# The causal mask of the first attention on VectorE, four heads at once, with new order tables

### Which function is being tuned?

```python
scores = jnp.einsum('bqhd,bkhd->bhqk', q, k) / np.sqrt(HEAD_DIM).astype(np.float32)
scores = jnp.tanh(scores.astype(jnp.float32) / CAP) * CAP          # 16 heads of 8, CAP = 50
causal = jnp.tril(jnp.ones((S, S), dtype=bool))                    # S = 256
scores = jnp.where(causal[None, None], scores, -jnp.inf)
probs = jax.nn.softmax(scores, axis=-1)
y = jnp.einsum('bhqk,bkhd->bqhd', probs, v).reshape(B, S, N_HEADS * HEAD_DIM)
```

### Which lines change?

VectorE multiplies the mask in, for four heads in one instruction. Its 4 instructions per lane stand as steps of their own between the preparation of q and the division by the denominator. TensorE waits for one mask per group where it waited for the second of two. The wait for the constants that stood before GpSimd's first mask is not repeated, as VectorE waits for the constants earlier. The order tables are new throughout for TensorE, ScalarE, VectorE, GpSimd and the DMA queues' engine; VectorE's has 704 steps where it had 688, and GpSimd's 52 where it had 84, and the other three keep their number of steps.

```diff
 ORDER = dict(
-    pe=("01010231230010132102323123230000110010100000012013202010000011101121001023010111100123112321220120220112"
...
+    pe=("01010123320011012323232301320000010101000010201013210200000011111012021000120311111310001023122212111223"
...
-    pool=("132000112233000011010100211223211322223333330011220033000000111122112121323232323333"),
-    sp=("00100111232323230100011102222333132300000011111212222323333301022133"))
+    pool=("3102003121230011202000330000111111211222333222233333"),
+    sp=("00001113122233230000111102222331332300001001111122222233333300112332"))
...
-    pool_pairs=[("a_masked", HEADS // 2), ("b_summed", HEADS // 2)],
-    dve_heads=[("b_row_max", HEADS)],
+    pool_pairs=[("b_summed", HEADS // 2)],
+    dve_heads=[("a_masked", QUADS), ("b_row_max", HEADS)],
...
                     i = m - 1
-                    pe.wait_ge(*after(L + ("masked" if causal else "summed"), 2 * m))
+                    if causal:
+                        pe.wait_ge(*after(L + "masked", m))
+                    else:
+                        pe.wait_ge(*after(L + "summed", 2 * m))
...
                     yield from dve_split_q(e, L)
                     e.memset(stat[:, 3, :], 0.0).then_inc(sem("a_rope_done"), 1)
+                    tri = K("causal")[:, 0:P].unsqueeze(1).unsqueeze(1).broadcast_to([P, 4, TT, P])
+                    for quad in range(QUADS):
+                        yield 25 + 4 * quad + 4
+                        e.wait_ge(*after("a_exp", 4 * (quad + 1) // EXP_HEADS))
+                        n = 4 * quad % RING
+                        v = PR[:, n:n + 4, :].rearrange("p j (t k) -> p j t k", t=TT)[:, :, :, 0:P]
+                        e.tensor_tensor(v, v, tri, ALU.mult).then_inc(sem("a_masked"), 1)
                     yield from dve_attend(e, 25, L)
...
                     yield from pool_split_k(e, 14, L, 32)
-                    tri = K("causal")[:, 0:P].unsqueeze(1).unsqueeze(1).broadcast_to([P, 2, TT, P])
-                    for pair in range(HEADS // 2):
-                        yield 25 + 2 * pair + 2
-                        e.wait_ge(*after("a_exp", (2 * pair + 1) // EXP_HEADS + 1))
-                        if pair == 0:
-                            e.wait_ge(consts_in, 32)
-                        n = 2 * pair % RING
-                        v = PR[:, n:n + 2, :].rearrange("p j (t k) -> p j t k", t=TT)[:, :, :, 0:P]
-                        e.tensor_tensor(v, v, tri, ALU.mult).then_inc(sem("a_masked"), 1)
```

More of the change, by code:

```diff
@@ L111 @@
-    pool=("132000112233000011010100211223211322223333330011220033000000111122112121323232323333"),
-    sp=("00100111232323230100011102222333132300000011111212222323333301022133"))
+    pe=("01010123320011012323232301320000010101000010201013210200000011111012021000120311111310001023122212111223"
+        "12230222222113110203332033322223233233233010132133030203333330311232010231031221311331220000002002000003"
+        "00303321210121300130110110310111011001000000001002202202120212021200212213322103103131021113301331331111"
+        "21330130313211231012023213211303212222230120310233300232232321122032222130010031223331323112323332312233"
+        "31111323230000332002002200000323030232220331111301011103131030100301101102210121021012111212102101331002"
+        "22013223223321323133230021212213233000222232303211313203213330323321023030300010033030310232021221211010"
+        "11001121233133113202020322211322121003023333333223313122133210011203333000221121120213233010100033130011"
+        "1111011222222330323232322323223323233333"),
@@ new lines @@
+    act=("01010312100123233223001011033322232100000010100101101201202103001101202012013112131231232213212322002323"
+        "03232233010133001333331021200113322231021013321313222333002020000000030300100110111111001111210101210232"
+        "02320321312322312031030312020201231203200303113123213123122111232313033032322222222313323331333320200003"
+        "01010311011110102200222212002033033013330211001301221212301000000120010102312032303201111130232131213111"
+        "323303111321222222302222103333333333022201021311033002130111132220223232332313233323"),
@@ new lines @@
+    dve=("01230101120323230103012013032010102131222321323301010012321002321000103000000031121012010111113031200220"
+        "02010101312223322312100000121130131303003000030030202020032311312121311211111212121231133133113322222222"
+        "22222333223302333302302223333333333000000000111000111100111110101010000200000020200000012122102122322123"
+        "32032011133333210111111310303111110112302322010302222212220222333120122220122201030003211011333133333313"
+        "33332113331310011310022220120320120203002300013102222031211212120311331131121323030300300223303031223320"
+        "22332221202111121213130020003332333322221333212020001101113332300333330020111312221002200300110030333311"
+        "11210212121121313132203000001032122323211121212123233233233332333222222233333333"),
```

### What did one profiled run look like?

The page is one execution under the profiler, slowest core; times in us unless marked ns, Lnnn a source line. Parts: engine busy times, 40 slices in busy tenths (PEclk is TensorE's granted clock), DMA queues, the critical chain, the costliest instruction groups (busy, mean ns, idle before and its releaser), DMA issues.

```text
span 630.4 us, 15131 instructions; the slowest of 8 cores (623.3 to 630.4 us)
## 1 busy us (share of the span) xinstructions
PE 482.7 (77%) x6552; PEld 317.5 (50%) x6552; DVE 383.0 (61%) x854; ACT 333.5 (53%) x698; POOL 120.7 (19%) x96
## 2 busy tenths in 40 slices
PE   4746878786677888886776856888989978738797
PEld 3413345454243433555554655656667656425576
DVE  5660001285975742665563855499997499799950
ACT  3557998641234667563232001232689998714466
POOL 9924673310023554410000000000000000000000
PEclk9955888997778998987565565777999997759999
DMA  7355000017044000111202100000000000000001
GB/s 181 136 136 115 1 3 1 2 33 168 2 103 100 3 3 2 19 20 20 29 21 30 21 4 4 3 1 1 2 0 1 1 1 1 1 0 1 1 1 33
DMA packets 33870, 18.96 MB, mean 30 GB/s; under 512 B 19148, under 2 KB 32652, under 8 KB 32972
## 3 DMA queue, kind: packets, MB, share of 16 engines
q1 hardware_dynamic: 33804, 18.00, 12.7%
HBM read 11.18 MB, written 6.72 MB: 28 GB/s over the span
## 4 chain that ended last, share of the span: by engine, by line
PE 38%; DVE 28%; ACT 15%; DMA 9%; issue 7%; POOL 2%; SPq 1%; DVEq 0%; ACTq 0%; POOLq 0%
PE ps L869 6%; PE ps L476 4%; DVE bands L1071 4%; DVE bands L1065 4%; PE ps L449 3%; DMA bands<-q_out 3%; PE ps L338 3%; PE ps L1122 3%; PE ps L341 2%; DVE arena L763 2%; PE ps L1138 2%; PE ps L1102 2%; ACT arena L501 2%; ACT arena L499 2%; ACT arena L492 2%
## 5 line engine op out<-in xcount | busy, mean ns | idle before, releaser
L449 PE MATMUL ps<-bands 128*128 128x256 bf16 (+1 forms) x256 | 49.3, 297 | 29.5 <-ACT arena L492 10.0
L501 ACT ACTIVATE arena<-ps,eps 128x512 f32<-128x512 f32 x64 | 42.1, 684 | 33.5 <-PE ps L449 33.4
L1166 ACT ACTIVATE bands<-ps,eps,small 128x128 f32<-128x128 f32 x128 | 47.9, 455 | 12.3 <-PE ps L1122 10.9
L763 DVE TENSOR_REDUCE arena<-ps 128x2 f32<-128x512 f32 x64 | 41.5, 686 | 15.8 <-PE ps L716 15.2
L785 POOL TENSOR_TENSOR arena<-arena 128x512 f32<-128x512 f32 x32 | 41.1, 1301 | 48.9 <-PE ps L476 38.9
L449 PEld LDWEIGHTS ps<-bands 128*128 128x128 bf16 x256 | 19.4, 106 | 60.2 <-issue 19.0
L869 PE MATMUL ps<-arena,bands 32*32 32x16 f32 (+1 forms) x1984 | 35.4, 212 | 15.7 <-DVE arena L942 8.1
L618 POOL TENSOR_TENSOR arena<-arena,const_sb 128x512 f32<-128x512 f32 x32 | 39.8, 1273 | 39.4 <-ACT arena L499 39.4
L869 PEld LDWEIGHTS ps<-arena,bands 32*32 32x32 f32 x1984 | 30.0, 135 | 26.9 <-issue 15.5
L1102 PEld LDWEIGHTS ps<-const_sb,bands 128*128 128x128 f32 x256 | 35.9, 214 | 8.6 <-DVE bands L1206 5.8
L1122 PE MATMUL ps<-w_sb,arena 128*128 128x512 f32 x64 | 35.3, 637 | 5.9 <-ACT bands L1166 4.9
(11 more groups left out here) (271 smaller groups left out, 1036.5 us busy)
## 6 DMA issues: line engine op xcount, KB each, us to landing
bands<-q_out SPq DMA_DIRECT2D x8, 384.0 KB, 5.3
w_sb<-weights_dram SPq DMA_DIRECT2D x1, 2284.0 KB, 17.5
q_out<-arena SPq DMA_DIRECT2D x8, 192.0 KB, 2.6
bands<-k_out SPq DMA_DIRECT2D x4, 384.0 KB, 5.7
const_sb<-consts_dram SPq DMA_DIRECT2D x1, 1360.0 KB, 9.4
q_out<-arena SPq DMA_DIRECT2D x8, 128.0 KB, 2.6
k_out<-arena SPq DMA_DIRECT2D x4, 192.0 KB, 2.5
x<-x_dram_in SPq DMA_DIRECT2D x4, 128.0 KB, 4.2
```

What stands on the lines that cost most here:

```text
L449: ins = pe.matmul(ps[:, BANK, t * SEQ:(t + 1) * SEQ - lo], KX[:, hk, t * P:(t + 1) * P], QX[:, h, lo:SEQ], start=True, stop=True)
L501: act.activation(PR[:, n % RING, 0:width], scores, ACT.Exp, scale=scale, bias=ZERO)\
L763: e.tensor_reduce(neg_max[:, :, n], ps[:, BANK + n % 2, :].rearrange("p (t k) -> p t k", t=TT), AX_X, ALU.max, negate=True).then_inc(sem(" ...
L1166: ins = e.activation(gated[:, r, n, :], ps[:, BANK + 1, n * P:(n + 1) * P], ACT.Identity, bias=ZERO, scale=small[:, 3, expert:expert + 1])
```

### How long did it take before?

| what | value |
|---|---|
| median of 3 runs | 632.38 us (631.35 to 634.72) |
| the profiled execution: own time / span of the slowest core | 632.14 us / 630.4 us |
| spans of the 8 cores | 623.3 to 630.4 us |
| busy: TensorE (PE) | 482.7 us, 77% |
| busy: VectorE (DVE) | 383.0 us, 61% |
| busy: ScalarE (ACT) | 333.5 us, 53% |
| busy: GpSimd (POOL) | 120.7 us, 19% |
| chain that ended last: PE / DVE / ACT / DMA / issue / POOL | 38 / 28 / 15 / 9 / 7 / 2% |

### What did the forecast say?

The prediction took ScalarE to set the pace in the first attention, with little of the mask on the path that sets the end. It reckoned 632.4 - 2.6 (masks in the chain) - 1 (ring buffers) = 628.8 us, between 619 and 638.

### Did it help?

Run time went down by 0.85%.

The kernel after takes 627.19 us (median of 20 runs, 624.5 to 633.5) where the kernel before takes 632.69 us (median of 20 runs). The ratio is 0.9915, with a 95% interval of 0.9889 to 0.9941: 5.5 us less. The profiled execution took 631.66 us, with spans of the cores from 616.0 to 629.9 us.

The account below looks back on a forecast made before the run.

Parts of the forecast that it names:

- the step that made most of the forecast: First attention, chain of waits: a pair of masks stands twice (2.51, 2.49 us); with 1.22 us in their place, 2.6 us less.
- The price of the mask: First attention: a group's mask, 2.5 us on GpSimd, should take about 1.2 us on VectorE, from a 1.22 us sum.
- The waits of TensorE for the mask: First attention: TensorE's weighted sums wait 3.6 us for GpSimd in all, said to agree in size with the 2.6 us.
- ScalarE sets the pace: First attention, about 45 to 128 us: ScalarE, busy 8.40 of 10 and 11.47 of 12 us, was taken to set the pace.
- The further 1 us from ring buffers that come free sooner: First attention: about 1 us more may be gained, as ScalarE has 1.6 us idle in the first stretch.
- The rest of the mask time hides behind ScalarE: First attention: mask time beyond the counted gains saves nothing, as ScalarE's tanh and exp stay the same.
- makes the range wider: Later stages: the new tables reorder them by an amount the profile doesn't give, widening the range beyond the mask alone.
- The way to a slower kernel: Late first attention: masks on VectorE hold another lane's normalization; three holds cost 8.4 us, giving 638 us; slower by over 0.5%: 0.19.

### Why the prediction came out as it did

The forecast was 628.8 us, in a range of 619 to 638 us, and the kernel takes 627.19 us (ratio 0.9915). The direction and the size held, but the step that made most of the forecast did not: that the number came this close is luck.

The main cause: the new order of the steps shortens the layers behind the second layer of experts, which the mask doesn't touch, and the short mask keeps that order from losing as much before them. In the medians over the cores of the profiled executions the part behind the second experts takes 324.9 us where it took 332.8 us, 7.9 us less, while the kernel after reaches that point level with the kernel before (292.0 and 291.3 us). Neither change alone gives a gain clear of noise. With the new order and the mask left on GpSimd the time is 631.67 us (ratio 0.9970, interval 0.9938 to 1.0002): the later part is nearly as short (326.3 us), but the last lane arrives at 296.0 us; with the new order and the mask done twice on VectorE it arrives at 300.0 us. With the mask on VectorE and the old order it is 632.54 us (0.9990). In every kernel measured with the new order of the later steps, whatever stood ahead of it, the later part took 324.3 to 326.3 us; in every one with the old order 332.7 to 334.5 us.

Point by point:

- The price of the mask was taken from a VectorE sum of the same size, 1.22 us. It held: 1.224 us for four heads, in place of two masks of 1.27 us on GpSimd. Per element of a partition that is 1.20 ns against 2.49 ns. The Trainium skill's page "GPSIMD Engine Reference", section 4.1 Engine selection, puts GpSimd at about twice VectorE's time for elementwise operations with two inputs; the trace agrees, with 2.1 times.
- The waits of TensorE for the mask went from 3.6 to 0.5 us, as forecast in kind.
- That ScalarE sets the pace was read from its 8.40 of 10 and 11.47 of 12 us. The same rows give TensorE 7.94 and 11.46 us, so they don't single ScalarE out.
- The step that failed: "with 1.22 us in their place that is 2.6 us less". Two pairs of masks stood in the chain of waits, 5.0 us together, and what the new mask is shorter was taken off the time in full. With the mask moved but the old order kept, the kernel takes 0.9990 of the time before (0.9962 to 1.0018), and with no mask at all 1.0007 (0.9979 to 1.0036). For the first pair, 2.51 us long, TensorE stood only 0.55 us. Behind the second stood another wait: with that mask gone, TensorE waits 2.78 us for VectorE a few steps later (2.68 us for the mask before; both on core 2). Behind that wait its clock is at 1.2 GHz for the next layer's products, as it was before for the weighed heads, and the last lane's attention ends at 136.3 us instead of 135.8. The further 1 us from ring buffers that come free sooner did not come in the old order either.
- "The rest of the mask time hides behind ScalarE": in the old order all of it hid. In the new order it hides only while it is short, as far as one longer mask shows. The first attention is packed more tightly there (ScalarE runs 23.9 of 26 us between 92 and 118 us where it ran 19.4), and a mask that takes twice as long on VectorE makes the kernel 10.2 us slower (637.42 us).
- The new tables were named as something that "makes the range wider". They were more than that: the part that became shorter is the later one, and the profile before could not give its amount.
- The way to a slower kernel was a mask that holds another lane's normalization on VectorE, with 638 us. With a mask of 1.22 us it did not come. The doubled mask takes 637.42 us, but the nearness is no proof of that way: there TensorE waits 5.3 us for the masks themselves and 1.3 us for normalized heads, and in the kernel before it waited 2.0 us for these (core 2).

What the later part gained goes along with TensorE's clock. In one execution of the kernel after, core 1 (span 616.0 us) and core 3 (629.9 us) run the same program. Core 1 behind the second experts (stretch, its length, then the busy columns; the granted clock is the third number from the end, where 1.00 is 2.4 GHz throughout and 0.50 is 1.2 GHz throughout):

```profile
292.00:400.00 108.00, 80.31 (x2958) 63.46 (x2958) 66.48 (x154) 21.76 (x50) 0.00 (x0) 0.59 0.08 14
400.00:480.00 80.00, 67.28 (x511) 50.13 (x511) 64.38 (x101) 50.91 (x115) 0.00 (x0) 0.91 0.00 1
480.00:560.00 80.00, 60.99 (x296) 43.11 (x295) 69.83 (x93) 61.49 (x128) 0.00 (x0) 0.94 0.00 1
560.00:616.00 56.00, 42.95 (x253) 31.66 (x251) 34.08 (x48) 28.14 (x75) 0.00 (x0) 1.00 0.03 10
```

Core 3, the same stretches:

```profile
292.00:400.00 108.00, 83.03 (x2943) 64.98 (x2942) 63.73 (x150) 21.61 (x49) 0.00 (x0) 0.57 0.10 16
400.00:480.00 80.00, 65.91 (x549) 48.87 (x550) 65.16 (x103) 42.69 (x98) 0.00 (x0) 0.81 0.00 1
480.00:560.00 80.00, 65.28 (x302) 46.52 (x301) 65.02 (x95) 64.77 (x131) 0.00 (x0) 0.89 0.00 1
560.00:616.00 56.00, 45.52 (x229) 34.01 (x228) 44.84 (x57) 27.15 (x71) 0.00 (x0) 0.91 0.01 3
```

And core 1 of the kernel before:

```profile
292.00:400.00 108.00, 76.08 (x3054) 59.54 (x3052) 59.40 (x157) 20.89 (x46) 0.00 (x0) 0.58 0.10 16
400.00:480.00 80.00, 69.18 (x721) 51.74 (x720) 71.77 (x104) 45.96 (x108) 0.00 (x0) 0.89 0.01 1
480.00:560.00 80.00, 61.60 (x265) 42.55 (x264) 64.53 (x95) 62.37 (x124) 0.00 (x0) 0.83 0.00 1
560.00:616.00 56.00, 48.24 (x268) 36.41 (x269) 43.97 (x59) 28.80 (x77) 0.00 (x0) 0.91 0.01 3
```

A stretch's time at 1.2 GHz is its length times twice what the clock lacks of 1.00. Over the four stretches that is 113 us on core 1 after, 151 us on core 3 after and 146 us on core 1 before. The part behind the second experts took 323.3, 332.1 and 330.6 us on them. So on core 3, which spends as long at 1.2 GHz as before, the later part is as long as before; on core 1, which spends less, the part is shorter by just under a quarter of a microsecond for each microsecond less at 1.2 GHz (8.8 / 38 and 7.3 / 33). Over the eight cores the median time at 1.2 GHz between 400 and 615 us went from about 52 to about 30 us. The clock may not be all: with the new order and the mask on GpSimd two cores with 140 and 143 us at 1.2 GHz in that part took 328.7 and 328.5 us for it, some 2 us less than two cores of the kernel before with 144 us (330.6 and 330.8 us). This is how the two go together, not a run that changed the clock alone: whether the new order keeps TensorE fed and the clock then adds its part, or something else moves both, stays open. So does which of the reordered steps do it: with the new order only up to the end of the second experts, or only behind it, the kernel took 648.5 and 648.4 us, as the halves don't fit together, and no smaller part of the tables was tried. One rival is out: in the kernel after the second lane ends its second experts 46.9 us ahead of the last lane (32.7 us before), but with the new order only up to there it is 47.0 us ahead and the later part, in the old order, takes 334.5 us.

### What carries over to other kernels?

A piece on the chain of waits isn't a gain yet: ask which wait ends next, and take the piece out altogether in one run (here the kernel without any mask, at 1.0007 of the time) before making it cheaper. Where engines run in a fixed order that was made for given durations, a change of one operation and the new order are one change; measure the new operation in the old order and the old operation in the new order (0.9990 and 0.9970 here, 0.9915 together) before crediting either. An operation moved to an engine that is idle isn't free there: with the mask done twice on VectorE, 19.5 us more of its work on each core made the kernel 10 us slower than with it done once.

### What did the runs show of the hardware?

GpSimd and VectorE held each other up. In the kernel after, GpSimd's first subtraction of 32x256 elements (a part of k) took 3.30 us; the same instruction took 0.66 us a little later. Core 2, GpSimd:

```profile
33.55 3.30 POOL L401 TENSOR_TENSOR arena<-arena 32x256 f32<-32x256 f32 x1 [4.09 <-ACT arena L393]
37.38 0.66 POOL L404 TENSOR_TENSOR arena<-arena 32x256 bf16<-32x256 f32 x1 [0.53 <-ACT arena L396]
...
42.47 0.66 POOL L401 TENSOR_TENSOR arena<-arena 32x256 f32<-32x256 f32 x1 [1.26 <-ACT arena L393]
```

VectorE in that time:

```profile
33.62 0.28 DVE L385 CAST arena<-arena 128x256 bf16<-128x256 f32 x1
33.83 0.40 DVE L596 TENSOR_TENSOR arena<-arena 128x256 f32<-128x256 f32 x1
34.16 0.41 DVE L386 TENSOR_TENSOR arena<-arena 128x256 f32<-128x256 f32 x1
...
35.92 0.41 DVE L386 TENSOR_TENSOR arena<-arena 128x256 f32<-128x256 f32 x1
...
38.98 0.41 DVE L599 TENSOR_TENSOR arena<-arena 32x256 f32<-32x256 f32 x1 [2.66 <-ACT arena L574]
```

VectorE ran without a gap until 36.33 us, mostly operations with two operands in SBUF, and GpSimd ended 0.5 us later. On core 6 of the same execution the same meeting went the other way, and why isn't shown: GpSimd took 0.67 us and VectorE's cast beside it 0.75 us in place of 0.28:

```profile
34.10 0.67 POOL L401 TENSOR_TENSOR arena<-arena 32x256 f32<-32x256 f32 x1 [4.65 <-ACT arena L393]
```

```profile
34.17 0.75 DVE L385 CAST arena<-arena 128x256 bf16<-128x256 f32 x1
```

The other seven cores show 3.29 to 3.30 us; in the kernel before, where VectorE's work lay otherwise, no instruction of this line took more than 0.87 us on any core. The long subtraction stands in the chain of waits of core 3, on the way to the first exp, but it is not why that exp ends 4.6 us later than before: on core 6, without it, the first exp ends at 54.2 us, and the median of the cores is 54.7 us. The Trainium skill's page "GPSIMD Engine Reference", section 8 Key points, says that GpSimd shares its way into SBUF with VectorE and that VectorE's instructions with two SBUF inputs contend for it; this trace agrees, with 3.30 us in place of 0.66 us.

A microsecond more of TensorE at 1.2 GHz went with just under a quarter of a microsecond more of the later part (8.8 us for 38 us between two cores of one execution). The Trainium skill's page "TensorE: Matmul & The Clock Gate", section "HAM oscillation — how this bites in real kernels", reckons half of the time spent at half the clock as lost. By that the 38 us would be an estimate of 19 us; the trace has 8.8 us, and the measurement decides. TensorE was busy 74 to 84% of these stretches on the faster of the two cores, so other engines may set the pace in the rest; no run tests this.
